# Splitting half of the expert weights beside the output projection instead of all of them beside attention

## What was changed

Attention splits experts 0 to 15, one a head: a piece of 320 columns in every even step. Experts 16 to 31 are split in the output phase, in 64 pieces of 640 columns, four per tile, through two buffers. The semaphores of the pieces now live through both phases. The order of each engine in the output phase is in the diff.

```diff
@@ attention_phase, SyncE
-                if not (prev is None and i == 0) and (i < NT or prev is False and i == NT):
-                    sp.wait_ge(we_lo_done, h * NT + i)
-                    store_piece(h, i - 1)
-                    if prev is not False or i + 1 < NT:
-                        load_piece(h, i + 1)
+                n = i // 2
+                if i % 2 == 0 and not (prev is None and i == 0) and (i < NT or prev is False and i == NT):
+                    sp.wait_ge(we_lo_done, h * PIECES + n)
+                    if n == 0:
+                        store_piece(h - 1, PIECES - 1)
+                    else:
+                        store_piece(h, n - 1)
+                    if prev is not False or n + 1 < PIECES:
+                        load_piece(h, n + 1) if n + 1 < PIECES else load_piece(h + 1, 0)
@@ attention_phase, ScalarE (GpSimd alike with piece_low)
-                if i < NT:
-                    piece_high(h, i)
+                if i < NT and i % 2 == 0:
+                    piece_high(h, i // 2)
@@ output_phase, SyncE
+            def load_piece(m):
+                wait(sp, we_lo_done, H * PIECES + m - 1)
+                sp.dma_start(we_in[m % 2][:, :].rearrange("p (s f) -> p s f", s=1), piece_of("wexp", m)).then_inc(
+                    we_loaded[m % 2], 16)
+            def store_piece(m):
+                sp.wait_ge(we_lo_done, H * PIECES + m + 1)
+                sp.dma_start(piece_of("wsplit", m), we[m % 2][:, :, :]).then_inc(we_out[m % 2], 16)
+            def next_pieces(t, which):
+                for m in which:
+                    store_piece(LATE * t + m)
+                    if LATE * t + m + 2 < LATE * NT:
+                        load_piece(LATE * t + m + 2)
             load_z(0)
             for t in range(4):
                 load_hid(t)
             load_z(1)
+            for m in range(2):
+                load_piece(m)
             for t in range(NT):
+                next_pieces(t, (0, 1))
                 sp.wait_ge(acc_done, t + 1)
...
                 if t + 4 < NT:
                     load_hid(t + 4)
+                next_pieces(t, (2, 3))
                 sp.wait_ge(gate_done, t + 1)
@@ output_phase, GpSimd
+            def piece_low(m):
+                pool.wait_ge(we_hi_done, H * PIECES + m + 1)
+                pool.tensor_tensor(we[m % 2][:, 1, :], we_in[m % 2][:, :], we[m % 2][:, 0, :],
+                                   ALU.subtract).then_inc(we_lo_done, 1)
             for t in range(NT + 1):
                 if t < NT:
                     bias(t)
                 if t:
                     root(t - 1)
+                    for m in (2, 3):
+                        piece_low(LATE * (t - 1) + m)
+                if t < NT:
+                    for m in (0, 1):
+                        piece_low(LATE * t + m)
@@ output_phase, ScalarE
+            def piece_high(m):
+                act.wait_ge(we_loaded[m % 2], 16 * (H * PIECES // 2 + m // 2 + 1))
+                act.wait_ge(we_out[m % 2], 16 * (H * PIECES // 2 + m // 2))
+                act.activation(we[m % 2][:, 0, :], we_in[m % 2][:, :], ACT.Copy, scale=WS)
+                act.activation(we_in[m % 2][:, :], we_in[m % 2][:, :], ACT.Copy, scale=WS).then_inc(we_hi_done, 1)
             for t in range(NT):
+                for m in (0, 1):
+                    piece_high(LATE * t + m)
                 high_half(t)
+                piece_high(LATE * t + 2)
                 exponentials(t)
+                piece_high(LATE * t + 3)
```

More of the change, by code:

```diff
@@ L41 @@
 PIECE = WCOLS // PIECES
+EARLY = E // 2
+LATE = 4
+WIDE = WCOLS // LATE
 PLAN_COLS = P + NT + E + 2 * SLOTS + NB + 1 + E + NT + 1
@@ L295, in _, with attention_phase @@
             act.wait_ge(tables_in, 80)
-def attention_phase(nc, d, x_hi, x_lo, early):
+def attention_phase(nc, d, x_hi, x_lo, early, piece_sems):
     ident, mask, cos, sin, bqk, bv, w_in, w_hi, w_lo = early
+    we_loaded, we_out, we_hi_done, we_lo_done = piece_sems
     with ExitStack() as ctx:
@@ L373, in attention_phase @@
         wo_lo_done = sem("wo_lo_done")
[L374 to L377, removed]
         block = ctx.enter_context(nc.Block())
@@ L445, in piece_of @@
             def piece_of(name, h, i):
-                e, c = h * (E // H) + i // PIECES, i % PIECES
-                whole = d[name][e] if isinstance(e, int) else d[name][bass.ds(e, 1)].rearrange("a p f -> (a p) f")
-                return whole.rearrange("p (s f) -> p s f", f=WCOLS)[:, :, c * PIECE:(c + 1) * PIECE]
+                whole = d[name][h] if isinstance(h, int) else d[name][bass.ds(h, 1)].rearrange("a p f -> (a p) f")
+                return whole.rearrange("p (s f) -> p s f", f=WCOLS)[:, :, i * PIECE:(i + 1) * PIECE]
             def load_piece(h, i):
@@ L510, in _ @@
             for i in range(2):
-                sp.wait_ge(we_out[i], 16 * H * NT // 2)
+                sp.wait_ge(we_out[i], 16 * H * PIECES // 2)
             sp.wait_ge(z_out, 16 * 4 * H)
@@ L816, in piece_high @@
             def piece_high(h, i):
-                act.wait_ge(we_loaded[i % 2], 16 * (h * (NT // 2) + i // 2 + 1))
-                wait(act, we_out[i % 2], 16 * (h * (NT // 2) + i // 2))
+                act.wait_ge(we_loaded[i % 2], 16 * (h * (PIECES // 2) + i // 2 + 1))
+                wait(act, we_out[i % 2], 16 * (h * (PIECES // 2) + i // 2))
                 act.activation(we[i % 2][:, 0, :], we_in[i % 2][:, :], ACT.Copy, scale=WS)
@@ L904, in piece_low @@
             def piece_low(h, i):
-                pool.wait_ge(we_hi_done, h * NT + i + 1)
+                pool.wait_ge(we_hi_done, h * PIECES + i + 1)
                 pool.tensor_tensor(we[i % 2][:, 1, :], we_in[i % 2][:, :], we[i % 2][:, 0, :],
@@ L922, in step, with output_phase @@
                     z_low(got[0], got[2])
-                if i < NT:
-                    piece_low(h, i)
+                if i < NT and i % 2 == 0:
+                    piece_low(h, i // 2)
             heads(pool, step)
-def output_phase(nc, d, wo_hi, wo_lo, route):
+def output_phase(nc, d, wo_hi, wo_lo, route, piece_sems):
     tok_at, expert_of, w_at, w_new = route
+    we_loaded, we_out, we_hi_done, we_lo_done = piece_sems
     with ExitStack() as ctx:
@@ L986, in output_phase @@
         which = sb("which", [1, SLOTS])
+        we_in = [sb(f"we_in_c{i}", [P, WIDE]) for i in range(2)]
+        we = [sb(f"we_c{i}", [P, 2, WIDE], F16) for i in range(2)]
         p_out = [ps(f"p_out{i}", [P, 512]) for i in range(2)]
@@ L1059, in load_hid, with piece_of @@
                 sp.dma_start(hid[t % RING][:, :], d["h"][t * P:(t + 1) * P, :]).then_inc(hid_in[t % RING], 16)
+            def piece_of(name, m):
+                e, c = EARLY + m // LATE, m % LATE
+                return d[name][e].rearrange("p (s f) -> p s f", f=WCOLS)[:, :, c * WIDE:(c + 1) * WIDE]
+            def load_piece(m):
[10 more added lines that the diff above has]
+                        load_piece(LATE * t + m + 2)
             load_z(0)
@@ L1078, in _ @@
                 sp.wait_ge(row_out[i], 16 * len(range(i, NT, 3)))
+                if i < 2:
+                    sp.wait_ge(we_out[i], 8 * (H * PIECES + LATE * NT))
         @block.gpsimd
@@ L1588, in build @@
         x_lo = keep(ctx, "x_lo", [P, DC, T], F16)
+        sem = lambda name: ctx.enter_context(nc.semaphore(name))
+        piece_sems = ([sem(f"we_loaded{i}") for i in range(2)], [sem(f"we_out{i}") for i in range(2)], sem("we_hi_done"),
+                      sem("we_lo_done"))
         with ExitStack() as to_attention:
@@ L1601, in build @@
             embed_phase(nc, d, x_hi, x_lo, early)
-            attention_phase(nc, d, x_hi, x_lo, early)
+            attention_phase(nc, d, x_hi, x_lo, early, piece_sems)
         route = (keep(ctx, "tok_at", [P, SLOTS], U32), keep(ctx, "expert_of", [P, SLOTS]), keep(ctx, "w_at", [1, SLOTS], I32),
@@ L1606, in build @@
         wo_lo = x_lo[:, :, :].rearrange("p c (a n) -> p (c a) n", n=D)
-        output_phase(nc, d, wo_hi, wo_lo, route)
+        output_phase(nc, d, wo_hi, wo_lo, route, piece_sems)
         expert_phase(nc, d, route)
```

## The computation

```python
h = embedding[x] + lora_A.T[x] @ lora_B.T * 16                  # 2048 tokens x 512
h = h + attention(layernorm(h))     # 16 heads of 128; weights sign(s) * exp(|s| - max|s|), masked scores are 0
x = layernorm(h)
scores = softmax(x @ wg.T)                                      # 32 experts
weights, idx = top_k(scores, 8); weights /= sum(weights)
g, u = x @ w1[e], x @ v1[e]                                     # 512 x 192 each
h = h + sum over the 8 experts of (silu(g) * u) @ w2[e] * weight
```

## The kernel as it stood

| | us |
|---|---|
| median of 3 runs | 2848.78 |
| profiled execution | 2844.72 |
| its span | 2842.8 |
| busy TensorE / VectorE / ScalarE / GpSimd | 2456.0 / 2164.9 / 1818.6 / 1874.2 |
| load of a piece (160 KB) / store, issue to landing, median | 2.7 / 2.3 |
| issue of a piece's store on SyncE, median | 0.559 |
| load of a quarter of a z group (1 MB), issue to landing, median | 11.0 |
| z groups' load at the start of the projection, 1880 to 1960 us | 224 GB/s |
| reciprocal root on GpSimd / normalize on VectorE, one tile | 0.549 / 0.546 |

### Its profile

The page is one execution under the profiler, slowest core; times in us unless marked ns, Lnnn a source line. Parts: engine busy times, 40 slices in busy tenths (PEclk is TensorE's granted clock), DMA queues, the critical chain, the costliest instruction groups (busy, mean ns, idle before and its releaser), DMA issues. The chain is left out here.

```text
span 2842.8 us, 70790 instructions
## 1 busy us (share of the span) xinstructions
PE 2456.0 (86%) x23840; PEld 1723.1 (61%) x23840; DVE 2164.9 (76%) x4253; ACT 1818.6 (64%) x3683; POOL 1874.2 (66%) x1944
## 2 busy tenths in 40 slices
PE   7678988988988988888888888669988998999993
PEld 2356666666666666666666666444446666776772
DVE  6379998998998998998998999847774444454553
ACT  1188887887887887887887888820004444454551
POOL 5377887887887887887887887621105665666662
PEclk9889999999999999999999999889998999999997
DMA  5043233232232232222232232353308888888888
GB/s 171 32 119 102 56 90 86 58 91 84 61 91 82 64 91 77 68 89 79 64 91 78 68 91 77 94 192 128 117 35 204 195 212 205 204 177 202 174 194 241
DMA packets 206580, 329.30 MB, mean 116 GB/s; under 512 B 28800, under 2 KB 130048, under 8 KB 199744
## 3 DMA queue, kind: packets, MB, share of 16 engines
q1 hardware_dynamic: 167776, 231.23, 25.8%
q0 software_dynamic: 37632, 91.25, 16.3%
q10 hardware_dynamic: 864, 3.03, 0.3%
HBM read 374.06 MB, written 122.83 MB: 175 GB/s over the span
## 5 line engine op out<-in xcount | busy, mean ns | idle before, releaser
L897 POOL TENSOR_TENSOR a<-a,sign 128x512 f32<-128x512 f32 (+3 forms) x640 | 640.5, 1027 | 226.7 <-ACT a L790 209.5
L784 ACT ACTIVATE a<-p_score 128x512 f32<-128x512 f32 (+3 forms) x640 | 363.9, 569 | 106.9 <-PE p_score L550 106.1
L706 DVE SCALAR_TENSOR_TENSOR wt_lo<-p_turn,wt_hi 128x512 f16<-128x512 f32 (+3 forms) x640 | 369.8, 604 | 70.7 <-ACT wt_hi L801 63.1
L565 PE MATMUL p_turn<-ident_a,a 128*128 128x128 f32 x2176 | 346.6, 278 | 76.9 <-DVE wt_lo L706 65.4
L583 PE MATMUL p_z<-wt_hi,v_hi 128*128 128x128 f16 x2176 | 392.5, 222 | 18.2 <-DVE wt_lo L706 18.2
L1439 POOL DMA_INDIRECT scratch_sum<-y,tok_at x160 | 253.9, 1587 | 210.5 <-ACT y L1508 115.0
L583 PE MATMUL p_z<-wt_hi,v_lo 128*128 128x128 f16 x2176 | 392.7, 222 | 0.0
L583 PE MATMUL p_z<-wt_lo,v_hi 128*128 128x128 f16 x2176 | 392.7, 222 | 0.0
L565 PEld LDWEIGHTS p_turn<-ident_a,a 128*128 128x128 f32 x2176 | 259.4, 142 | 200.2 <-issue 95.4
L1469 PE MATMUL p_up<-xd_hi,wd 128*128 128x128 f16 x3840 | 343.0, 220 | 42.4 <-issue 16.9
L801 ACT ACTIVATE wt_hi<-p_turn 128x512 f16<-128x512 f32 (+3 forms) x640 | 355.6, 573 | 23.9 <-PE p_turn L565 22.3
(11 more groups left out here) (179 smaller groups left out, 6580.8 us busy)
## 6 DMA issues: line engine op xcount, KB each, us to landing
wd<-scratch_wsplit SPq DMA_DIRECT2D x160, 1280.0 KB
we_in<-in_wexp SPq DMA_DIRECT2D x256, 160.0 KB, 2.7
scratch_wsplit<-we SPq DMA_DIRECT2D x256, 160.0 KB, 2.3
inv_row<-scratch_inv SPq DMA_DIRECT2D x64, 256.0 KB, 3.4
scratch_z<-z_half SPq DMA_DIRECT2D x64, 256.0 KB, 2.0
zs<-scratch_z SPq DMA_DIRECT2D x16, 1024.0 KB, 11.0
w_in<-in_wqkv SPq DMA_DIRECT2D x16, 768.0 KB, 4.3
sum<-scratch_sum SPq DMA_DIRECT2D x8, 1024.0 KB, 10.0
```

The lines of the kernel that those rows point to most:

```text
L565: last = pe.transpose(p_turn[s][:, j * P:(j + 1) * P], a[i % 4][:, (b + j) * P:(b + j + 1) * P], ident[:, :])
L706: v.scalar_tensor_tensor(wt_lo[p % 2][:, b:b + m, :], p_turn[(bank_no(p) + n) % 2][:, 0:m * P].rearrange("p (j n) -> p j n", j=m), PS, wt_ ...
L784: act.activation(a[i % 4][:, c0:c0 + w], p_score[s][:, 0:w], ACT.Abs, scale=SCORE).then_inc(abs_done, 1)
L897: pool.tensor_tensor(a[i % 4][:, cols], a[i % 4][:, cols], sign[i % 4][:, cols], ALU.mult).then_inc(signed_done, 1)
```

## Timing with the edit

Change in run time: +3.5%.

The changed kernel took 2956.6 us (median of 4 runs, 2945.47 to 2964.7) against 2852.77 us for the kernel before in the same comparison (4 runs): the ratio is 1.0354, with a 95% interval of 1.0324 to 1.0384. The profiled execution took 2945.47 us, its span is 2943.6 us; it is the shortest of the four.

What follows compares the result with a forecast made beforehand. In attention no engine alone sets the pace, VectorE comes nearest; in the output projection a loop of waits delays TensorE. Sum: 2849 - 28 (attention) + 96 (loop) + 17 (late start) = 2934 us, range 2880 to 2985.

Steps and rivals of the forecast that it cites:

- the extra time of a tile: Output projection: the next tile's transpose comes later after the exponentials, 6 us a tile, 96 us over 16 tiles.
- a late start: Start of the output projection: first two pieces queue behind two z groups of 4 MB while the first root waits, 17 us.
- attention's gain: Attention: losing 128 of 256 pieces gives back a fifth of ScalarE's part, 28 us (5 to 60).
- a loop of waits: Output projection: fourth piece's split, buffer, next load and GpSimd's order delay the next root; 12.9 us from exponentials to transpose.
- The waiting part: Output projection: exponentials to next transpose take 12.9 us where about 7 us were taken before, so 6 us a tile.
- The strongest way to the other side: Attention gives back 65 us, the output projection's partly hidden loop costs 32 us: 2816 us; faster by over 0.5% had 0.10.

## Afterwards

### Why the prediction of a slower kernel was right, and which of its terms were off

The prediction was 2934 us (2880 to 2985), slower; 2956.6 us were measured. The mechanism was the one forecast, and its largest term, the extra time of a tile, was sized a fifth too small: 96 us were put down for it, and it measured 121.7. The two small terms, a late start and attention's gain, missed by 5 and 6 us, both the other way, and hid part of that.

**The main cause: a loop of waits in the output projection.** The prediction said that busy time was not the limit there, but that the engines' order tied one tile's exponentials to the next tile's root: ScalarE splits the fourth piece behind the exponentials, only its subtraction frees the buffer for the load of the next tile's second piece, and GpSimd takes that piece's subtraction and the bias ahead of the root. The trace shows this chain link by link. Summed were 12.9 us from the exponentials to the next transposes; 12.7 us were measured in the mean of 15 tiles (13.65 in the one that was followed through the timelines), where the kernel before took 6.4 us and some 7 had been taken. A tile went from 13.50 to 21.61 us, 121.7 us for the 15 intervals, and 105 us of it is TensorE's wait for the normalized tile (108.2 us against 3.2). The runs show that it is the loop and not the work: with the same work and bytes, splitting the fourth piece ahead of the exponentials gave 2888.5 us, putting the root ahead of the pieces on GpSimd 2867.5 us, and four buffers in place of two 2865.3 us, against 2956.6 us. The bytes alone cost something only where loads of 4 MB in all stood ahead of a piece's load and two buffers had to wait for it: two tiles of some 24 us in each of the first two of these kernels, none with four buffers.

**The tile's extra was sized at 6 us and measured 8.1.** The waiting part was right: from the exponentials to the transposes a tile took 6.3 us more (12.7 in place of 6.4). The missed term is TensorE's clock: the sum took the matmuls behind the wait at their old pace, and from the transposes to the exponentials a tile took 1.9 us more (8.7 in place of 6.8). After a wait of 7.25 us the granted clock fell from 0.97 to 0.50 (1.2 in place of 2.4 GHz), and it was back at 1.00 by 2066 us, 6.4 us after the transposes had begun. The eight list matmuls behind the transposes kept TensorE busy for 3.3 us a tile in place of 1.9 (42.9 and 24.6 us over 13 tiles), the four transposes for 1.1 in place of 0.7, which together is that 1.9 us. With four buffers, where a tile that was looked at had a wait of 1.8 us, the lists took 1.9 us a tile as before. One tile of the kernel before had been reckoned at 14.0 us from a count of matmuls; between the roots it is 13.50, which entered the sum only through the 7 us. The Trainium skill, in "TensorE: Matmul & The Clock Gate", section "What's actually happening", says that a gate lets through half of the pulses of the 2.4 GHz clock after idle time and all of them once the engine has been busy; this trace agrees, with 0.50 in the tile that was followed and with all 64 transposes at 0.42 us or more, where the median of the kernel before is 0.27.

**The late start was sized at 17 us and measured 12.** The prediction queued the first two pieces behind 8 MB of attention's output at 220 GB/s, the mean of a window, and expected them near 40 us. They were ready 31.6 us after the output projection's first load (1880.5 against 1848.9 us): 8 MB and what goes with them passed at 397 GB/s from 1853 to 1879 us, while the queue was full. A mean over a window that contains pauses is not a rate.

**Attention's gain was right in kind.** A fifth of ScalarE's freed 131 us had been assumed and put at 28 us (a fifth is 26); the share itself was a guess that no row gave. The profiled execution shows 33.6 us, and those of the five kernels varied from it, whose attention is the same, 17.4 to 32.0 us, so the size depends on the execution. The rest turned into idle time: ScalarE's wait for TensorE's scores grew from 106.9 to 168.3 us. These are the two groups of the changed kernel's page:

```profile
L787 ACT ACTIVATE a<-p_score 128x512 f32<-128x512 f32 (+3 forms) x640 | 361.7, 565 | 168.3 <-PE p_score L553 167.5
...
L709 DVE SCALAR_TENSOR_TENSOR wt_lo<-p_turn,wt_hi 128x512 f16<-128x512 f32 (+3 forms) x640 | 367.7, 604 | 46.8 <-ACT wt_hi L804 43.6
```

VectorE, the engine nearest to setting attention's pace, stood idle ahead of its low halves for 46.8 us in place of 70.7 (43.6 and 63.1 us of it for ScalarE's high halves). These 24 us are of the size of attention's gain; that they are the whole of it was not tried.

**The strongest way to the other side** was that the loop is partly hidden and attention gives back 65 us, for 2816 us. Neither happened as the change was made. Only with the loop opened (four buffers, root first) and GpSimd's subtraction left out but for 8 columns was the kernel faster, 2826.5 against 2847.5 us.

**What was expected of an experiment and fell:** with four buffers and the root first, no wait of the pieces was left ahead of TensorE, and 2832 us were expected. 2879.9 us were measured, 17.05 us a tile. The sum had taken VectorE's chain at its old durations. GpSimd's subtractions lay beside that chain: a cast of 16 columns lasted 1.32 us in place of 0.17, a multiplication of 32 columns 1.21 in place of 0.24, and an operation on 8 columns 1.37 in place of 1.10. With the subtraction cut to 8 columns and all transfers kept, the tile took 13.59 us. So what remained was the hold-up of VectorE by GpSimd, with the lower clock behind TensorE's wait, and not the traffic.

### What to carry to other kernels

When work is moved to a phase where engines look idle, write down for each engine what stands ahead of what in its order, and follow the chain once around a tile: two buffers with a load in the middle and an in-order queue behind them can set the pace while every engine is below 75% busy. Place the filler behind the step that the bounding engine waits for, issue its loads at least one full tile ahead, and look at which instructions of VectorE run beside GpSimd's: on the critical chain, two that had taken about 0.2 us took over 1.2 here. An order that is better on one engine can be worse in sum, so it has to be measured: the root ahead of the pieces gave 89 us with two buffers and cost 15 us with four.

### What the runs showed of the hardware

- Some of VectorE's short operations were held until a GpSimd operation that ran beside them ended: a cast of 16 columns took 1.32 us beside a subtraction of 640 columns and 0.18 us without it; a multiplication of 32 columns took 1.21 us in place of 0.24. Others were not touched: statistics over 512 columns that began beside the bias addition took 0.695 us, as in the kernel before (0.694). The Trainium skill, in "SBUF — State Buffer", section "Who interferes with whom", says that a VectorE copy, cast or scalar operation in a two-port mode and a GpSimd instruction exclude each other for a whole instruction, and that reductions do not take part. The trace agrees: the held instructions, scalar operations and a cast, end within 0.05 us of GpSimd's. In which mode they ran it does not show.
- Transfers as such cost TensorE nothing that can be seen in this phase. In the kernel with four buffers, the root first and the subtraction cut to 8 columns, with 306 GB/s moving and the DMA engines 89% busy, TensorE was busy for 79.53 of 80 us, as at 112 GB/s in the kernel before (79.24).
- In the changed kernel a piece of 320 KB landed 3.7 us after its issue (median, output projection), one of 160 KB 3.1 us after (attention): twice the bytes for 0.6 us more, in two phases with different traffic. The first piece of the projection, issued behind eight loads of 1 MB, took 18.0 us.
